# Layer norms scaled on ScalarE, a tail variance summed with its constant, and another program order in a fused graph and attention kernel

## What was changed

The layer norms' scaling moves from VectorE, `(x - mean) * rs`, to ScalarE, `x * rs + shift`, with `shift = -mean * rs` made by VectorE. In the tail, ScalarE's square is scaled by 32**-0.5, each group of 32 squares has a 33rd column that holds the constant 1e-8, and one sum over 33 columns replaces a sum over 32 and an operation that divided and added the constant. The tables have new places for maxima, chunks, shared products and the steps of all engines. The diff, without the lines that only rename the steps' lists, the wait of the first transposed layer norm (like the second's), and the same square in the tail's second norm:

```diff
@@ -45,48 +45,50 @@
 SLOTS = 16
 MX_BANKS = 3
 
-MAX_TILES = [(2, 3, 1), (2, 0, 1), (3, 2, 1), (0, 0, 4), (3, 0, 1), (1, 2, 2), (2, 2, 1), (3, 3, 1),
-             (3, 1, 1), (1, 0, 2), (2, 1, 1)]
-MAX_SLOT = [0, 1, 3, 4, 5, 7, 8, 9, 12, 14, 15]
+MAX_TILES = [
+    (3, 1, 1), (2, 1, 1), (0, 0, 4), (2, 0, 1), (2, 2, 1), (1, 2, 2), (1, 0, 2), (3, 0, 1), (3, 2, 1), (2, 3, 1),
+    (3, 3, 1),
+]
+MAX_SLOT = [0, 2, 2, 5, 5, 8, 9, 9, 11, 14, 14]
 TILES = len(MAX_TILES)
 
 CHUNKS = [(0, e, 1) for e in range(4)] + [(1, e, 1) for e in range(4)] + [(2, 0, 2), (2, 2, 2), (3, 0, 4)]
-CHUNK_SLOT = [0, 1, 2, 3, 5, 5, 9, 9, 13, 14, 15]
+CHUNK_SLOT = [0, 2, 3, 3, 5, 5, 8, 9, 12, 14, 15]
 PT_OFF = [0, 2048, 3584, 4608]
 PT_W = 5120
 LAST_CHUNK = [3, 7, 9, 10]
 
-AV_SLOT = [6, 11, 16, 16]
-
-
-ADD_SLOT, ADD_PARTS = 10, 2
+AV_SLOT = [7, 13, 16, 16]
+
+
+ADD_SLOT, ADD_PARTS = 12, 2
 
 
 USES = [
-    ("mT", 0, 0, 1), ("q", 0, 1, 0), ("nat0", 0, 1, 1), ("nat1", 0, 3, 1), ("xnT", 0, 7, 0), ("L", 0, 7, 1),
-    ("LT", 0, 9, 0), ("hu0", 0, 10, 1), ("hu1", 0, 15, 0),
-    ("mT", 1, 0, 1), ("q", 1, 2, 0), ("msg0", 1, 2, 1), ("msg1", 1, 2, 0), ("nat0", 1, 5, 1), ("nat1", 1, 6, 1),
-    ("L", 1, 7, 0), ("fxT", 1, 9, 1), ("LT", 1, 9, 0), ("fxT_b", 1, 9, 0), ("h1T", 1, 14, 1), ("h1T_b", 1, 15, 0),
-    ("xn2T", 2, 0, 0), ("h2", 2, 1, 1), ("sxT", 2, 3, 0), ("h2_b", 2, 3, 1), ("mT", 2, 4, 1), ("q", 2, 6, 0),
-    ("L", 2, 7, 1), ("nat0", 2, 8, 0), ("LT", 2, 8, 1), ("kT", 2, 10, 0), ("nat1", 2, 11, 1),
-    ("mT", 3, 1, 0), ("nat0", 3, 3, 1), ("q", 3, 4, 0), ("foT", 3, 7, 1), ("L", 3, 7, 0), ("foT_b", 3, 8, 1), ("v", 3, 9, 0), ("nat1", 3, 9, 1), ("sxn", 3, 11, 1), ("fg", 3, 13, 0),
-    ("LT", 3, 14, 0), ("fg_b", 3, 15, 1),
+    ("mT", 0, 0, 1), ("q", 0, 3, 0), ("nat0", 0, 4, 1), ("nat1", 0, 5, 1), ("L", 0, 7, 1), ("xnT", 0, 8, 0),
+    ("hu0", 0, 11, 1), ("LT", 0, 12, 0), ("hu1", 0, 13, 0), ("mT", 1, 1, 1), ("q", 1, 2, 0), ("msg0", 1, 2, 1),
+    ("msg1", 1, 3, 0), ("nat0", 1, 4, 1), ("L", 1, 5, 1), ("nat1", 1, 7, 0), ("fxT", 1, 9, 1), ("LT", 1, 10, 0),
+    ("fxT_b", 1, 11, 0), ("h1T", 1, 11, 1), ("h1T_b", 1, 15, 1), ("h2", 2, 0, 0), ("xn2T", 2, 2, 1),
+    ("sxT", 2, 3, 1), ("mT", 2, 4, 0), ("L", 2, 5, 1), ("h2_b", 2, 5, 0), ("q", 2, 6, 0), ("LT", 2, 8, 1),
+    ("kT", 2, 9, 1), ("nat0", 2, 10, 0), ("nat1", 2, 12, 1), ("mT", 3, 1, 0), ("nat0", 3, 3, 1), ("q", 3, 3, 0),
+    ("foT", 3, 5, 1), ("nat1", 3, 8, 1), ("L", 3, 8, 0), ("v", 3, 9, 0), ("fg", 3, 12, 0), ("foT_b", 3, 13, 1),
+    ("LT", 3, 14, 0), ("sxn", 3, 14, 1), ("fg_b", 3, 15, 0),
 ]
 
-V_SLOT, OM_SLOT = 7, 0
+V_SLOT, OM_SLOT = 9, 0
 
 VECTOR_AT = {
-    "stats": (0, 0), "xn": (0, 3), "upd0": (0, 12), "upd1": (0, 15), "agg0": (1, 2), "agg1": (1, 4), "x2": (1, 5),
-    "stats2": (1, 5), "xn2": (1, 11), "nz": (3, 10), "gate": (2, 12), "gate2": (3, 1), "y": (0, 6), "xc": (0, 6),
-    "var": (0, 10), "xs": (1, 1), "nzf": (1, 14), "y2": (2, 2), "mean2": (2, 3), "xc2": (2, 3), "var2": (2, 4),
-    "xs2": (2, 13), "head": (3, 12), "head2": (3, 12), "out": (3, 15),
+    "stats": (0, 0), "xn": (0, 3), "upd0": (0, 12), "upd1": (0, 15), "agg0": (1, 2), "agg1": (1, 3), "x2": (1, 4),
+    "stats2": (1, 4), "xn2": (1, 10), "nz": (3, 11), "gate": (2, 11), "gate2": (3, 1), "y": (0, 7), "xc": (0, 8),
+    "var": (0, 13), "xs": (1, 2), "nzf": (1, 10), "y2": (2, 0), "mean2": (2, 1), "xc2": (2, 4), "var2": (2, 6),
+    "xs2": (2, 12), "head": (3, 12), "head2": (3, 12), "out": (3, 15),
 }
 SCALAR_AT = {
-    "adj": (0, 4), "lex": (2, 14), "sq": (0, 11), "sq2": (2, 4), "fex": (3, 11),
+    "xn": (0, 6), "xn2": (2, 0), "adj": (0, 6), "lex": (2, 14), "sq": (0, 9), "sq2": (2, 6), "fex": (3, 13),
 }
 POOL_AT = {
-    "rs": (0, 0), "rs2": (1, 8), "mix0": (3, 3), "mix1": (3, 4), "mix2": (3, 5), "mix3": (3, 15), "trs": (0, 12),
-    "g": (1, 0), "fx": (1, 5), "h1m": (1, 15), "trs2": (2, 7), "g2": (2, 13), "fo": (2, 13), "fmul": (3, 12),
+    "rs": (0, 4), "rs2": (1, 8), "mix0": (3, 3), "mix1": (3, 3), "mix2": (3, 6), "mix3": (3, 15), "trs": (0, 13),
+    "g": (0, 13), "fx": (1, 3), "h1m": (2, 2), "trs2": (2, 10), "g2": (2, 15), "fo": (2, 15), "fmul": (3, 13),
 }
 BANK = {(name, k): bank for name, k, _, bank in USES}
 
@@ -193,8 +195,10 @@
-    def __init__(self, first, sem, tile):
+    def __init__(self, first, sem, tile, squares):
         self.first = first
+        self.sqe = squares.rearrange("p (g d) -> p g d", d=D + 1)
+        self.sq = self.sqe[:, :, 0:D]
...
@@ -593,6 +599,7 @@
+            pool.memset(squares[:].rearrange("p a (g d) -> p (a g) d", d=D + 1)[:, :, D:D + 1], EPS_FFN)
...
@@ -637,11 +644,11 @@
                 if at == POOL_AT["trs"]:
-                    pool.wait_ge(t.dve.sem, t.dve.after(b, "ve"))
-                    power(t.pool, t.rs, t.ve)
+                    pool.wait_ge(t.dve.sem, t.dve.after(b, "vs"))
+                    power(t.pool, t.rs, t.vs)
...
@@ -790,7 +797,7 @@
                     elif name == "xn2T":
-                        pe.wait_ge(g_dve.sem, g_dve.after(v + 1, "xn2"))
+                        pe.wait_ge(g_act.sem, g_act.after(v + 1, "xn2"))
...
@@ -946,6 +953,13 @@
+                def normalise(b, src, two):
+                    act.wait_ge(g_dve.sem, g_dve.after(b, "shift" + two))
+                    for c in range(C):
+                        i = nc.scalar.activation(xn[:, c, :], src[:, c, :], ACT.Identity, bias=shift[:, c:c + 1],
+                                                 scale=rs[:, c:c + 1])
+                    i.then_inc(g_act.sem, 1)
...
@@ -961,6 +975,10 @@
+                        if ph.prep and at == SCALAR_AT["xn"]:
+                            normalise(v + 1, xin, "")
+                        if ph.prep and at == SCALAR_AT["xn2"]:
+                            normalise(v + 1, x2, "2")
...
@@ -974,10 +992,10 @@
                             if at == SCALAR_AT["sq"]:
                                 act.wait_ge(t.dve.sem, t.dve.after(b, "xc"))
-                                nc.scalar.activation(t.sq, t.xc, ACT.Square).then_inc(t.act.sem, 1)
+                                nc.scalar.activation(t.sq, t.xc, ACT.Square, scale=float(D) ** -0.5).then_inc(t.act.sem, 1)
...
@@ -1039,12 +1057,10 @@
-                def normalise(b, src, two):
+                def mean_shift(b, two):
                     dve.wait_ge(g_pool.sem, g_pool.after(b, "rs" + two))
-                    for c in range(C):
-                        i = nc.vector.tensor_scalar(xn[:, c, :], src[:, c, :], mv[:, c, 0:1], rs[:, c:c + 1],
-                                                    ALU.subtract, ALU.mult)
-                    i.then_inc(g_dve.sem, 1)
+                    nc.vector.scalar_tensor_tensor(out=shift[:], in0=mv[:, :, 0], scalar=-1.0, in1=rs[:], op0=ALU.mult,
+                                                   op1=ALU.mult).then_inc(g_dve.sem, 1)
...
@@ -1179,8 +1195,7 @@
                     def variance(two):
                         dve.wait_ge(t.act.sem, t.act.after(b, "sq" + two))
-                        step("vs" + two, nc.vector.tensor_reduce(t.vs, t.sq, AX.X, ALU.add))
-                        step("ve" + two, nc.vector.tensor_scalar(t.ve, t.vs, 1.0 / D, EPS_FFN, ALU.mult, ALU.add))
+                        step("vs" + two, nc.vector.tensor_reduce(t.vs, t.sqe, AX.X, ALU.add))
```

More of the change, by code:

```diff
@@ L203, in small @@
             return tile(f"{name}_{first}", NH * C)
-        self.y, self.xc, self.sq, self.xs = groups("ty"), groups("txc"), groups("tsq"), groups("txs")
+        self.y, self.xc, self.xs = groups("ty"), groups("txc"), groups("txs")
         self.fx, self.fo, self.mul = groups("fx"), groups("fo"), groups("fmul")
         self.g, self.w, self.u = self.y, self.sq, self.xs
-        self.sum, self.mean, self.vs, self.ve, self.rs = small("tsum"), small("tmean"), small("tvs"), small("tve"), small("trs")
+        self.sum, self.mean, self.vs, self.rs = small("tsum"), small("tmean"), small("tvs"), small("trs")
         self.fxT, self.nzf, self.h1r, self.h1m, self.out = [
@@ L213, in __init__ @@
         self.fmax, self.fsum, self.frec = [tile(f"{name}_{first}", C) for name in ("fmax", "fsum", "frec")]
-        self.dve = Steps(sem(f"tail_vector_{first}"), ("y", "sum", "mean", "xc", "vs", "ve", "xs", "nzf", "u", "w", "y2", "sum2",
-                                                       "mean2", "xc2", "vs2", "ve2", "xs2", "fmax", "fsub", "fsum", "frec", "fgs",
+        self.dve = Steps(sem(f"tail_vector_{first}"), ("y", "sum", "mean", "xc", "vs", "xs", "nzf", "u", "w", "y2", "sum2",
+                                                       "mean2", "xc2", "vs2", "xs2", "fmax", "fsub", "fsum", "frec", "fgs",
                                                        "out"), first)
@@ L301, in build @@
         rs = sb("rs", [P, C])
+        shift = sb("shift", [P, C])
         xn = sb("xn", [P, C, H])
@@ L351, in build @@
         mixed = sb("mixed", [P, C, NH, D])
-        tail_a = Tail(0, sem, lambda name, width: sb(name, [P, width])[:])
```

(24 more changed lines are left out.)

## The program it belongs to

```python
def gnn(x, adj):                       # x is already layer-normed, eps 1e-5
    h = x @ W_msg
    msg = einsum('bij,biu->bju', adj, h) / max(deg, 1)     # 0 where deg is 0
    return relu(x @ W_upd + msg + bias)

def ffn(x):                            # x layer-normed again, eps 1e-5
    sx = einsum('bsh,ndh->bnsd', x, hl_w) + hl_b           # 4 heads of 32
    q, k, v = per-head products of sx                      # 4 expert queries per head
    att = softmax(q k^T * 32**0.5 + causal)
    qkv = att @ v, 0 where sx == 0
    gs = softmax(out @ gate_w + gate_b)                    # over the 4 experts
    mixed = sum over experts of qkv * gs
    hn = layernorm(mixed + resid, eps 1e-8) * ln_g + ln_b  # resid: sx of batches 0 to 3
    hx = relu(hn @ fc1 + b1) @ fc2 + b2                    # 0 where hn == 0
    fout = layernorm(hx + hn, eps 1e-8) * fnorm_g + fnorm_b
    return fout * softmax(fout @ fgate)

x = x + gnn(layernorm(x), adj)
x = x + ffn(layernorm(x))
```

## The kernel as it stood

| | before |
|---|---|
| median of 3 runs | 1255.77 us (1252.88 to 1256.38) |
| profiled execution, its own time | 1255.02 us |
| its span in the profile | 1253.1 us |
| TensorE busy | 1115.6 us (89%) |
| VectorE busy | 970.0 us (77%) |
| ScalarE busy | 636.3 us (51%) |
| GpSimd busy | 594.5 us (47%) |
| chain that ended last | PE 63%, DVE 20%, issue 8%, ACT 2% |

### One profiled run, no edit

One profiled execution on the slowest core, in us unless ns is written; L12 is line 12 of the kernel. 1 busy time (PEld: TensorE's weight loads), 2 busy tenths in 40 slices (PEclk: granted clock), 3 DMA queues, 4 the chain that ended last, 5 costly groups with the idle time before them and its releaser, 6 DMA issues.

```text
span 1253.1 us, 30462 instructions
## 1 busy us (share of the span) xinstructions
PE 1115.6 (89%) x9492; PEld 644.7 (51%) x9584; DVE 970.0 (77%) x2173; ACT 636.3 (51%) x1330; POOL 594.5 (47%) x475
## 2 busy tenths in 40 slices
PE   4789899999999999999999999999999999998823
PEld 2446464555656455555655455565545555554412
DVE  3577767787878888887888878787888888777476
ACT  1245554645555555545555564555556555554411
POOL 2012352636464564547455463646456454747321
PEclk8789999999999999999999999999999999999956
DMA  3342333333413333241423323241333322130000
GB/s 108 96 125 73 107 81 95 83 104 80 119 49 97 93 82 95 79 115 46 131 66 87 102 67 107 77 120 50 96 93 83 95 80 74 53 101 7 19 17 17
DMA packets 81894, 102.37 MB, mean 82 GB/s; under 512 B 11700, under 2 KB 61364, under 8 KB 81844
## 3 DMA queue, kind: packets, MB, share of 16 engines
q1 hardware_dynamic: 81844, 101.72, 29.1%
HBM read 63.41 MB, written 23.07 MB: 69 GB/s over the span
## 4 chain that ended last, share of the span: by engine, by line
PE 63%; DVE 20%; issue 8%; ACT 2%; DVEq 1%; POOL 1%; POOLq 0%; ACTq 0%
PE O L708 10%; PE MX L678 9%; PE ST L693 8%; PE SH L744 6%; PE SH L715 4%; PE SH L789 4%; PE MX L682 3%; PE SH L761 3%; PE SH L756 3%; PE SH L736 3%; DVE mx L1027 2%; PE ST L696 2%; DVE xn L1045 2%; PE SH L778 2%; DVE zr L1145 2%
## 5 line engine op out<-in xcount | busy, mean ns | idle before, releaser
L1027 DVE TENSOR_REDUCE mx<-MX 128x1 f32<-128x384 f32 (+3 forms) x704 | 430.9, 637 | 113.5 <-PE MX L682 99.1
L886 ACT ACTIVATE PT<-ST 128x512 f32<-128x512 f32 (+1 forms) x704 | 361.3, 558 | 135.5 <-PE ST L696 131.9
L558 POOL TENSOR_TENSOR psum<-PT 128x768 f32<-128x768 f32 x128 | 229.8, 1816 | 178.6 <-ACT PT L886 172.3
L678 PE MATMUL MX<-KT,QT 96*128 96x512 f16 (+3 forms) x1024 | 255.8, 303 | 19.8 <-DVE mx L1027 15.9
L693 PE MATMUL ST<-QT,KT 98*128 98x512 f16 (+1 forms) x704 | 236.4, 364 | 4.3 <-ACT PT L886 2.0
L708 PE MATMUL O<-PT,V 128*32 128x512 f32 (+3 forms) x2048 | 181.8, 444 | 16.4 <-ACT PT L886 16.0
L678 PEld LDWEIGHTS MX<-KT,QT 96*128 96x128 f16 x1024 | 91.6, 98 | 158.8 <-issue 65.1
L682 PE MATMUL MX<-maskneg,identb 128*128 128x128 bf16 (+2 forms) x676 | 162.1, 240 | 0.0
L618 POOL TENSOR_TENSOR trs<-tve,mhalf 128x16 f32<-128x16 f32 x30 | 87.3, 2912 | 146.2 <-DVE tve L1183 144.9
L696 PE MATMUL ST<-masknegT,identb 128*128 128x128 bf16 (+1 forms) x640 | 147.8, 231 | 0.0
L618 POOL TENSOR_TENSOR rs<-ve,mhalf 128x4 f32<-128x4 f32 x32 | 32.6, 1018 | 195.3 <-DVE ve L1040 195.3
(11 more groups left out here) (179 smaller groups left out, 1701.0 us busy)
## 6 DMA issues: line engine op xcount, KB each, us to landing
QT<-q_scratch SPq DMA_DIRECT2D x128, 256.0 KB, 3.8
adj_i<-adj SPq DMA_DIRECT2D x16, 1024.0 KB, 6.4
q_scratch<-qhi SPq DMA_DIRECT2D x64, 128.0 KB
q_scratch<-qlo SPq DMA_DIRECT2D x64, 128.0 KB
mrep<-nonzero_scratch SPq DMA_DIRECT2D x64, 128.0 KB
xin<-x SPq DMA_DIRECT2D x16, 256.0 KB, 3.0
x2ring<-x SPq DMA_DIRECT2D x16, 256.0 KB, 2.5
KT<-khi SPq DMA_DIRECT2D x128, 32.0 KB, 3.1
```

The source lines that it names most:

```text
L558: pool.tensor_tensor(psum[:, e0:e0 + ne], first, second, ALU.add).then_inc(added, 1)
L678: nc.tensor.matmul(MX[:, mx_bank(n, pos), i * w:i * w + w], QT[0:96, n, e0 + i, P * c:P * c + P], KT[0:96, n, 0:w], start=(i == 0), stop=F ...
L886: nc.scalar.activation(PT[:, n % 2, a:a + ne * w], ST[:, (11 * n + c) % 2, 0:ne * w], ACT.Exp, scale=SCALE).then_inc(exp_done, 1)
L1027: nc.vector.tensor_reduce(mx[:, n % 2, e0:e0 + ne, c], tile, AX.X, ALU.max).then_inc(mx_free, 1)
```

## Timing with the edit

The kernel now needs 5.5% more time.

| | before | after |
|---|---|---|
| median | 1255.32 us (1252.88 to 1256.38, 4 runs) | 1324.91 us (1319.73 to 1327.97, 4 runs) |
| ratio | | 1.0553, 95% interval 1.0516 to 1.0590 |
| span of the profiled execution | 1253.1 us | 1317.8 us |
| VectorE busy | 970.0 us | 909.0 us |
| ScalarE busy | 636.3 us | 695.4 us |

A forecast was written before the change was run, and what follows sets the result against it. TensorE was taken to bound the steady stretch, busy 968.39 of 1020 us. From 1255.8 us, 17 us of shorter waits less 5 us for new ones gave 1244 us, between 1226 and 1261 us eight times in ten.

The forecast's parts named there:

- 17 us of such waits: TensorE's waits for VectorE over 1020 us: 13 us from the low-half wait, 4.5 us from the reduced-maxima wait.
- the low-half wait: TensorE's 9.7 us wait for the maxima's low half; expected to go with the first mask product four slots behind.
- the reduced-maxima wait: TensorE's 6.8 us wait for reduced maxima; should halve without VectorE's 3.9 us block, 4.5 us over 1020 us.
- the new waits: Waits of the new order that no profile row showed; 5 us set against the gain, nothing for the two ends.
- VectorE's lighter load: About 6 us less VectorE work per iteration, not on the path itself; counts only where TensorE waits for VectorE.
- about 6 us less VectorE work an iteration: Layer norm scalings of 3.9 and 1.4 us and the tail's two constants, 1.4 us, leave VectorE; two shifts come.
- the two shifts, called tiny: Two shift operations added to VectorE in place of the scalings; called tiny, with no size given.
- ScalarE's eight scalings: Eight operations added to ScalarE, 55% busy: 344 ns each as VectorE's fast form, 2.8 us an iteration.
- The way to the slower side that I named: Gate delays last probabilities; TensorE's exponentials wait grows 1 to 2.5 us in 16 iterations, rest brings 10: 1270 us; slower 0.22.

## Afterwards

### Why the prediction was wrong

I forecast 1244 us, between 1226 and 1261 us; the kernel took 1324.91 us. The step that failed is the one from less VectorE work to shorter waits of TensorE for VectorE. The sum took 17 us of such waits off, set 5 us against them for the new order, and left no room for VectorE coming later although it has less to do. It came later, by 4.6 us an iteration.

**The main cause is VectorE's instruction fetch, which the sum had no term for.** VectorE's program reaches it by DMA, over a queue that the profile names `instruction`, in packets of 8,192 bytes, which are blocks of 128 instructions. The change made VectorE's program shorter, 24 instructions ahead of its loop and 10 within. By the places of the stops, this moved the loop's start across a boundary between blocks, so that the loop touched four blocks instead of three. VectorE then waited for its own code at each of the loop's ten back edges: 3.2 us at the edge and 1.4 us more some ten instructions on. The instruction packets rose from 21 to 71, five for each back edge. With 24 idle instructions ahead of the loop and nothing else changed, the changed kernel took 1254.8 us, 70 us less; with 6, which leave the loop in four blocks, it took 1322.6 us (one run); and the kernel before, with 100 of them, which put its loop over four blocks too, took 1312.4 us.

**How 4.6 us became 7.3.** In the changed kernel nine iterations took 709.34 us, 78.8 us each; with the loop back in three blocks ten took 714.82 us, 71.5 us each. Busy time is the second number of each row, the changed kernel's first:

```profile
357.53:1066.87 709.34, 643.11 (x5383) 376.91 (x5382) 500.12 (x1125) 391.04 (x820) 351.55 (x271) 0.94 0.28 81
```
```profile
352.09:1066.91 714.82, 674.01 (x5941) 402.83 (x5980) 554.92 (x1251) 429.69 (x911) 390.11 (x301) 1.00 0.31 87
```

Per iteration TensorE was idle 7.4 instead of 4.1 us, and busy 71.5 instead of 67.4 us for the same work, at a mean granted clock of 0.94 instead of 1.00. So 3.3 us of the 7.3 are waiting, and 4.1 us are work at a lower clock (71.5 us at 0.94 is 67.2 us at 1.00). In one iteration it stood at 0.50 from 546 to 552 us, behind the stop, and at 0.50 to 0.75 from 522 to 526 us, behind shorter waits for ScalarE and VectorE. With the loop in three blocks such shorter waits are there too, but the mean clock stays at 1.00; why they go with a lower clock in the one kernel and not in the other stays open.

**That the low-half wait would go with the new order: right, but hidden.** In the changed kernel it grew from 9.7 to 24.1 us between 300 and 1070 us, because VectorE came late out of its stop, and the kernel before, with its loop over four blocks, had 35.6 us of it in the old order. With the loop in three blocks the changed kernel's list has no such wait.

**That the reduced-maxima wait would halve: right in direction.** It fell from 6.8 to 4.5 us once the fetch was gone. In the same order it was 8.4 us with the old operations, so there the relief of VectorE did nearly halve it, and the order gave part of that back.

**That 5 us would cover the new waits: the term that was too small.** Beside the fetch, the new order brought waits of TensorE for the last maximum ahead of their transpose (7.6 us between 300 and 1070 us), for ScalarE's copy of the transposed layer norm (5.7 and 2.4 us) and for the low half of the keys (4.9 us): 20.6 us, where 5 us over 1020 us had been set, 3.8 us over this stretch. The wait for exponentials grew from 10.1 to 12.4 us besides. What was won is less: the three waits for low halves of maxima and queries that went had been 9.7, 3.0 and 1.8 us in the kernel before, and 2.3 us came off the reduced maxima, 16.8 us in all. The kernel before has this row for ten iterations:

```profile
355.55:1071.41 715.86, 679.79 (x5921) 393.86 (x5981) 592.60 (x1330) 395.73 (x830) 387.56 (x301) 1.00 0.31 87
```

Beside the row of the changed kernel with its loop in three blocks, TensorE's idle time rose from 3.6 to 4.1 us an iteration, where the forecast needed it to fall, and its busy time fell from 68.0 to 67.4 us. So without the fetch the change took 0.9992 of the time before, interval 0.9976 to 1.0008, and not the 0.99 of my sum.

**That VectorE's lighter load counts only where TensorE waits: right, and it counted for nothing in the end.** The new order took 1253.6 us with the old operations and 1254.8 us with the new ones, both with the loop in three blocks. The old order, with the new operations at two places on ScalarE that I chose, took 1270.1 us; TensorE then waited for ScalarE's exponentials twice an iteration, 20.8 us in the stretch where it had been 10.1. Two sizes were off as well. I had about 6 us less VectorE work an iteration, and its busy time fell by 61 us for 16 elements, 3.8 us each: the two shifts, called tiny, take 0.9 us, and the gate's first multiply and the sum with the residual became 0.7 and 0.6 us longer (1234 to 1896 ns, 682 to 1253 ns). With the old operations in the new order these two took 1896 and 1152 ns, so that comes with the order; why is open. And ScalarE's eight scalings, estimated at 344 ns each or 2.8 us, took 484 to 487 ns each, 3.9 us.

**The way to the slower side that I named** was the gate: its first multiply waiting for a product, and holding back ScalarE's last exponentials. The multiply did wait and did become longer (0.5 us, and 1896 ns instead of 1234 ns), but TensorE's wait behind it grew only from 1.0 to 1.2 us an iteration, not to 2.5 us. It is not what made the kernel slower.

### What to carry to other kernels

In this kernel a loop of 284 instructions cost nothing to repeat in three blocks of 128, and 4.6 us an iteration in four. So an edit that adds or removes instructions ahead of a loop can cost more than it is worth; count the instruction packets of the profile before and after, and look for idle time by "issue" at the back edge, before any story on the order of work is believed. A comparison of two versions is fair only with the loops equally placed: a few idle instructions ahead of the loop put them there. And a wait of TensorE for an engine says only that this engine was late; ask what that engine itself had waited for.

### What was not expected of the hardware

- The instruction blocks are 8,192 bytes, by the packets. In the trace of the changed kernel four come 2.9 to 3.6 us apart at each back edge, and a fifth 30 to 32 us after them. Loops over three blocks (284 and 294 instructions) caused none; over four (284, 284 and 294) all were fetched anew. VectorE's loop began, counted from a boundary, 10 and 4 instructions ahead of it, or 114 behind it, in the slow cases, and 14 behind it in the fast ones. That the boundaries lie there is inferred, to within a few instructions, from where the second stop fell in the three slow kernels; the border between fast and slow is known only to lie between a shift of 6 and one of 24.
- The Trainium skill, page "Runtime: NRT & Kernel Launch", section "Instruction fetch mechanics", says that a taken branch to a page that isn't in the window of two forces a fetch before execution goes on. These traces agree that a taken branch can force such a fetch, with 3.2 us for it. The page gives the blocks as 16 KiB, or 256 instructions. For VectorE's program the measurement differs, though the profile's other instruction queue, q8, does carry packets of 16,384 bytes (29 in the kernel before and after alike). With boundaries 256 instructions apart the changed loop (from -10 to 274) and that of the kernel before, shifted (from 114 to 408), could not both have left a window of two blocks, and both did. And with blocks of 128, loops of 284 and 294 instructions touch at least three, more than two, and were not fetched anew.
- Behind VectorE's stops, 4.6 us in the iteration shown, TensorE's clock stood at 0.50 for about 6 us (546 to 552 us), and in all the lower clock cost more an iteration (4.1 us) than the waiting that was added to TensorE (3.3 us).
